# Attention with one fp32 exponential and V stationary in four column groups, four heads at a time

## What was changed

Four heads (a quad) are worked on together. The exponential is taken once, in fp32, 1024 columns at a time. In the value product the values (128 keys x 32) are stationary in fp32, and the exponentials move, 512 columns; the four heads' outputs go to partitions 0, 32, 64 and 96 of one bank. A second product with masks gives the denominators in the other bank. The context comes out turned, and GpSimd multiplies it by the turned reciprocals. Maxima are turned and copied once for four heads; those of the first quad are made between the last six chunks of the feed-forward (`EARLY`), those of the next quads between the scores (`AHEAD`).

```diff
+QD = 4
+NQ = H // QD
+STEPS = NQ * TT
+SLOTS = 3
+EARLY = (3, 3, 3, 3, 3, 1)
+AHEAD = (5, 5, 6, 0)
 # GpSimd
-                with pool.Fori(0, H // 2) as q:
...
-                            i = pool.tensor_tensor(phl[:, n, 1, k, :], pf[:, k, :], phl[:, n, 0, k, :], ALU.subtract)
+                for q in range(NQ):
+                    pool.wait_ge(s_cx, b * (2 * NQ) + (2 * q + 2))
+                    pool.wait_ge(s_recb, b * NQ + (q + 1))
+                    pool.tensor_tensor(ctxs, ctxs, recb, ALU.mult)
+                    pool.drain()
+                    pool.tensor_tensor(xnT[:, q, :], ctxs[:, 0, :], ctxs[:, 1, :], ALU.add).then_inc(s_ctx, 1)
 # ScalarE
-                        act.activation(pf[:, k, :], ringB[:, k % R, :], ACT.Exp, scale=exp_scale[:, 0:1])
-                        act.activation(phl[:, n, 0, k, :], ringB[:, k % R, :], ACT.Exp, scale=exp_scale[:, 0:1]).then_inc(sb_free, 1)
+                def exps(q, k):
+                    s = q * TT + k
+                    if s >= SLOTS:
+                        act.wait_ge(s_pv, b * PV_N + pv_done(s - SLOTS))
+                    for i in range(2):
+                        act.wait_ge(sb_full, b * SB_N + (2 * s + i + 1))
+                        act.activation(pe_exp[:, s % SLOTS, 2 * i:2 * i + 2, :],
+                                       (ringB, ringT)[i], ACT.Exp, scale=exp_scale[:, 0:1]).then_inc(sb_free, 1)
+                def context(q, part):
...
+                    act.activation(ctxs[:, part, :], ringO[:, 0, :], ACT.Copy).then_inc(s_cx, 1)
 # TensorE
+                if c >= NC - len(EARLY):       # in prepare, and so in the feed-forward's chunks
+                    e = c - (NC - len(EARLY))
+                    for m in range(sum(EARLY[:e]), sum(EARLY[:e + 1])):
+                        pe.wait_ge(sa_free, b * SA_N + (SA_A + m + R))
+                        pe.wait_ge(pt_free, b * PT_N + (PT_Q + m // (2 * TT) + 2))
+                        max_scores(m, 0)
-                def weigh(h, n):
...
-                    for tt in range(TT):
-                        for k in range(TT):
-                            for l in range(2):
-                                pe.matmul(ringO[:, 0, tt * VW:(tt + 1) * VW], phl[:, n, l, k, tt * P:(tt + 1) * P],
-                                          vv[:, k, bass.ds(h, 1), :], ...)
-                        for l in range(2):
-                            i = pe.matmul(ringO[:, 1, tt * VW:(tt + 1) * VW], phl[:, n, l, TT - 1, tt * P:(tt + 1) * P],
-                                          vd[:, bass.ds(h, 1), :], ...)
+                def column(bank, j):
+                    return ringO[j * HD:(j + 1) * HD, bank, :]
+                def weigh(q, k):
...
+                    for j in range(QD):
+                        h = q * QD + j
+                        pe.matmul(column(0, j), vf[:, k, h * HD:(h + 1) * HD], pe_exp[:, s % SLOTS, j, :],
+                                  start=(k == 0), stop=(k == TT - 1))
+                    for j in range(QD):
+                        e = pe.matmul(column(1, j), den_sum[:, k // (TT - 1), :], pe_exp[:, s % SLOTS, j, :],
+                                      start=(k == 0), stop=(k == TT - 1))
+                    e.then_inc(s_pv, 1)
+                def weigh_dca(q):
...
+                    for j in range(QD):
+                        e = pe.matmul(column(0, j), vdf[:, h * HD:(h + 1) * HD], pe_exp[:, (q * TT + TT - 1) % SLOTS, j, :],
+                                      start=True, stop=True)
+                for q in range(NQ):
+                    for k in range(TT):
+                        scores(q, k)
+                        if q < NQ - 1:
+                            ahead(q + 1, k)
+                        if k == 0 and q > 0:
+                            weigh(q - 1, TT - 1)
+                        if k == 1 and q > 0:
+                            weigh_dca(q - 1)
+                        if k > 0:
+                            weigh(q, k - 1)
+                    if q < NQ - 1:
+                        turn_max(q + 1)
-                turn_ctx(0) ...                # four turns of the context, with ScalarE's copies
 # VectorE
-                    split_values(...)          # the values in three bf16 parts
-                def lows(h, n): ...            # low parts of two key tiles
-                def sum_parts(h): ...          # then divide, both
+                def denominators(q):
+                    dve.wait_ge(s_pv, b * PV_N + (q * PVS + TT))
+                    dve.transpose(den_t[:, 0, :], ringO[:, 1, :]).then_inc(s_den, 1)
+                    dve.reciprocal(rec, ...)
+                    for part in range(2):
+                        dve.tensor_copy(den_t[:, part, :], rec[:, :, part:part + 1].broadcast_to([P, S // HD, HD]))
+                    dve.transpose(recb, den_t).then_inc(s_recb, 1)
```

More of the change, by code:

```diff
@@ L56 @@
 CODE = 2.0 ** 14
-PR = TT
 NV = 1 + TT // 2
@@ L77 @@
 TP_M = 0
-TP_C = TP_M + H
-TP_L = TP_C + TT
+TP_L = TP_M + NQ
 TP_N = TP_L + 2 * TT
@@ L84 @@
 SA_N = SA_O + R
-SB_O = TT * H
+STEPS = NQ * TT
+SLOTS = 3
+SB_O = 2 * STEPS
 SB_N = SB_O + TT - R
+PVS = TT + 1
+PV_N = NQ * PVS
+EARLY = (3, 3, 3, 3, 3, 1)
+AHEAD = (5, 5, 6, 0)
 def block_kernel(nc, x, ctx, g_xattn, g_ffn, Wq, bq, Wk, bk, Wv, bv, Wkv_dca, bkv_dca, qn_w, qn_b,
@@ L152, in block_kernel @@
         qkT = sb("qkT", [P, 2, H, S], F16)
[L153 to L161, removed]
+        vf = sb("vf", [P, TT, D], F32)
+        vdf = sb("vdf", [P, D], F32)
+        den_sum = sb("den_sum", [P, R, HD], F32)
+        pmx = sb("pmx", [P, QD * TT, S // DCA], F32)
+        mneg = sb("mneg", [P, QD * TT, 2], F16)
+        pe_exp = sb("pe_exp", [P, SLOTS, QD, S], F32)
+        rec = sb("rec", [P, S // HD, 2], F32)
+        ctxs = sb("ctxs", [P, 2, S], F32)
         gl = sb("gl", [P, R, S], F32)
@@ L169, in block_kernel @@
         xhl = ihl
+        phl = pe_exp[:, 0:R, :, :].rearrange("p r k t -> p (r k t)").bitcast(F16).rearrange(
+            "p (r l k t) -> p r l k t", r=R, l=2, k=TT)
+        pf = pe_exp[:, R, :, :]
+        den_t = gl
+        recb = it
         cen = phl[:, :, :, :, :].rearrange("p r l k t -> p (r l k t)").bitcast(F32).rearrange(
@@ L211, in block_kernel, with pv_done @@
         ringOb = ringO[:, :, :].bitcast(BF16)
+        ringA16 = ringA[:, :, :].rearrange("p a t -> p (a t)").bitcast(F16)
+        def pv_done(s):
+            return (s // TT) * PVS + s % TT + (2 if s % TT == TT - 1 else 1)
         s_init = sem("s_init")
@@ L249, in block_kernel @@
         s_mneg = sem("s_mneg")
-        s_pl = [sem("s_pl_pool"), sem("s_pl_dve")]
         s_pv = sem("s_pv")
-        s_of = sem("s_of")
+        s_cx = sem("s_cx")
+        s_den = sem("s_den")
+        s_recb = sem("s_recb")
         s_ctx = sem("s_ctx")
@@ L440, in inverse_root @@
                 pool.tensor_tensor(v, v, mhalf[:, 0:n], ALU.pow).then_inc(s_rstd, 1)
-            pool.sem_inc(s_pl[0], 1)
             inverse_root(rstd[:, :], TT, 1)
             def batch(b, last):
-                with pool.Fori(0, H // 2) as q:
-                    for n in range(2):
-                        for k in range(2):
-                            pool.wait_ge(sb_free, b * SB_N + q * (2 * TT) + (n * TT + k + 1 + R))
-                            i = pool.tensor_tensor(phl[:, n, 1, k, :], pf[:, k, :], phl[:, n, 0, k, :], ALU.subtract)
-                        i.then_inc(s_pl[0], 1)
+                for q in range(NQ):
+                    pool.wait_ge(s_cx, b * (2 * NQ) + (2 * q + 2))
+                    pool.wait_ge(s_recb, b * NQ + (q + 1))
+                    pool.tensor_tensor(ctxs[:, :, :].rearrange("p a t -> p (a t)"), ctxs[:, :, :].rearrange("p a t -> p (a t)"),
+                                       recb[:, :, :].rearrange("p a t -> p (a t)"), ALU.mult)
+                    pool.drain()
+                    pool.tensor_tensor(xnT[:, q, :], ctxs[:, 0, :], ctxs[:, 1, :], ALU.add).then_inc(s_ctx, 1)
                 for tt in range(0, TT, 2):
@@ L615, in batch @@
[L615 to L627, removed]
@@ L628, in batch, with maxima @@
-                exps(H - 1, 1)
-                turned_ctx(2)
-                turned_ctx(3)
+                def maxima(q):
+                    tp_wait(TP_M + q)
+                    act.activation(qT[QW:KW, q * QD:(q + 1) * QD, :].rearrange("p h t -> p (h t)"),
+                                   ringA16[QW:KW, :], ACT.Copy).then_inc(tp_free, 1)
+                def exps(q, k):
[4 more added lines that the diff above has]
+                        act.wait_ge(sb_full, b * SB_N + (2 * s + i + 1))
+                        act.activation(pe_exp[:, s % SLOTS, 2 * i:2 * i + 2, :].rearrange("p j t -> p (j t)"),
+                                       (ringB, ringT)[i][:, :, :].rearrange("p j t -> p (j t)"), ACT.Exp,
+                                       scale=exp_scale[:, 0:1]).then_inc(sb_free, 1)
@@ new lines, in context @@
+                def context(q, part):
```

(195 more changed lines are left out.)

72 lines of the change are left out of this document (7 added, 65 removed).

## The program it belongs to

```python
q = _ln((x @ Wq + bq).reshape(b, s1, H, HD), qn_w, qn_b)
kv = concat([y_main @ Wk + bk, y_main @ Wv + bv]).reshape(b, s2, H, 2 * HD)
k, v = _ln(kv[..., :HD], kn_w, kn_b), kv[..., HD:]
ctx = softmax(q @ k.T * SCALE) @ v            # per head, 496 keys
ctx_dca = softmax(q @ k_dca.T * SCALE) @ v_dca  # per head, 16 keys
ctx = ctx + ctx_dca
x = x + tanh(g_xattn[0]) * (ctx @ Wo + bo)
x = x + tanh(g_ffn[0]) * ffn(layernorm(x))
```

## The kernel as it stood

| | before |
|---|---|
| time, median of 3 runs (lowest to highest) | 2037.89 us (2036.14 to 2040.53) |
| profiled execution: its own time, span | one of 2040.53, 2037.89, 2036.14 us (not marked which), 2039.8 us |
| TensorE matmul busy | 1719.4 us (84%) |
| VectorE busy | 966.6 us (47%) |
| ScalarE busy | 843.5 us (41%) |
| GpSimd busy | 326.9 us (16%) |
| TensorE clock, mean of the span | 0.878 |

### Profiler output for the unedited kernel

How to read it: one execution, slowest core, us unless ns; L and a number is a source line. 1 busy time by engine, 2 the same in 40 slices (tenths; PEclk the granted TensorE clock), 3 DMA queues, 4 the chain that set the end, 5 groups by cost and what they waited for, 6 DMA issues and landing times.

```text
span 2039.8 us, 30597 instructions
## 1 busy us (share of the span) xinstructions
PE 1719.4 (84%) x9560; PEld 879.0 (43%) x9560; DVE 966.6 (47%) x1899; ACT 843.5 (41%) x1296; POOL 326.9 (16%) x290
## 2 busy tenths in 40 slices
PE   1543667789999977889999977799999977799998
PEld 1321334544444434534444434444444445444443
DVE  4999868743452057633451068632541178610101
ACT  3996277622123247522223257431223277422222
POOL 1000013211111123211111123111111123111111
PEclk8555967789999977889999977889999967899999
DMA  7784100012223320022222220022233210023332
GB/s 240 261 271 152 42 1 0 1 47 80 75 93 93 94 89 0 1 62 78 78 92 95 83 84 0 1 78 78 67 104 93 72 68 0 1 88 100 100 108 87
DMA packets 82399, 161.08 MB, mean 79 GB/s; under 512 B 13728, under 2 KB 32672, under 8 KB 82304
## 3 DMA queue, kind: packets, MB, share of 16 engines
q1 hardware_dynamic: 82304, 159.84, 24.5%
HBM read 130.45 MB, written 29.36 MB: 78 GB/s over the span
## 4 chain that ended last, share of the span: by engine, by line
issue 68%; PE 19%; POOL 8%; ACT 2%; DVE 1%; POOLq 1%; DVEq 0%; ACTq 0%; PEldq 0%
PE ringB L908 9%; POOL phl L450 4%; POOL ihl L457 3%; PE ringO L918 2%; PE ringT L918 2%; PE ringO L821 2%; ACT phl L613 1%; PE ringA L755 1%; PE ringA L769 1%; PE ringA L780 1%; ACT pf L612 1%; PE ringB L810 0%; PE ringO L825 0%; DVE pmx L1222 0%; POOL rstd L440 0%
## 5 line engine op out<-in xcount | busy, mean ns | idle before, releaser
L908 PE MATMUL ringB<-xT,wgu 128*128 128x512 f16 x3072 | 693.0, 383 | 3.5 <-ACT xT L640 3.5
L908 PEld LDWEIGHTS ringB<-xT,wgu 128*128 128x128 f16 x3072 | 302.5, 99 | 372.3 <-issue 15.8
L1345 DVE SCALAR_TENSOR_TENSOR it<-ringB,mu,gl 128x512 f32<-128x512 f32 x128 | 96.1, 751 | 764.5 <-PE ringB L908 763.7
L457 POOL TENSOR_TENSOR ihl<-it,ihl 128x512 f16<-128x512 f32 x128 | 159.5, 1246 | 972.9 <-ACT ihl L659 972.9
L655 ACT ACTIVATE gl<-ringB,dg 128x512 f32<-128x512 f32 x128 | 88.0, 687 | 369.5 <-PE ringB L908 369.3
L612 ACT ACTIVATE pf<-ringB,exp_scale 128x512 f32<-128x512 f32 x256 | 179.4, 701 | 122.6 <-PE ringB L810 122.6
L450 POOL TENSOR_TENSOR phl<-pf,phl 128x512 f16<-128x512 f32 x128 | 147.7, 1154 | 439.5 <-ACT phl L613 439.2
L659 ACT ACTIVATE ihl<-it 128x512 f16<-128x512 f32 x128 | 80.6, 630 | 332.4 <-DVE it L1345 332.4
L1222 DVE TENSOR_REDUCE pmx<-ringA 128x32 f32<-128x512 f32 x256 | 164.0, 684 | 74.7 <-PE ringA L780 73.2
L918 PE MATMUL ringO<-wdn,ihl 128*128 128x512 f16 x768 | 186.6, 379 | 0.3 <-POOL ihl L457 0.3
L918 PE MATMUL ringT<-wdn,ihl 128*128 128x512 f16 x768 | 186.6, 379 | 0.0
(11 more groups left out here) (195 smaller groups left out, 1782.3 us busy)
## 6 DMA issues: line engine op xcount, KB each, us to landing
wgu<-wscratch SPq DMA_DIRECT2D x128, 512.0 KB, 4.0
wdn<-wscratch SPq DMA_DIRECT2D x128, 256.0 KB, 2.7
wscratch<-xnT SPq DMA_DIRECT2D x32, 512.0 KB, 2.9
wscratch<-xnT SPq DMA_DIRECT2D x32, 256.0 KB, 2.2
phl<-L_ffn_gate_W_packed_dram SPq DMA_DIRECT2D x32, 128.0 KB, 2.7
phl<-n_L_ffn_up_W_packed_dram SPq DMA_DIRECT2D x32, 128.0 KB, 2.8
xn<-in_x_dram SPq DMA_DIRECT2D x4, 1024.0 KB, 5.2
x_sb<-in_x_dram SPq DMA_DIRECT2D x4, 1024.0 KB, 5.4
```

Source lines behind the costliest of these rows:

```text
L457: pool.tensor_tensor(ihl[:, n, 1, :], it[:, n, :], ihl[:, n, 0, :], ALU.subtract).then_inc(s_il, 1)
L908: i = pe.matmul(ringB[:, m, :], w[:, wl, m, k, :], xT[:, xl, k, :], start=(k == 0 and e == 0), stop=(k == KT - 1 and e == 2))
L1345: dve.scalar_tensor_tensor(it[:, n, :], ringB[:, 1, :], mu[:, bass.ds(c, 1)], gl[:, n, :], ALU.mult, ALU.mult).then_inc(s_it, 1)
```

## Forecast, written ahead of the run

TensorE was taken to become the limit: 30 us against 28.6 per four heads, 22 us slower over 16 sets, plus 22 us for maxima in the feed-forward, less 7 us for turns: 2075 us, range 1935 to 2180.

## On the chip

New time over old: 1.0093, so slower.

| | before | after |
|---|---|---|
| time, median (lowest to highest) | 2037.66 us (2036.14 to 2040.53, 4 runs) | 2058.22 us (2055.22 to 2059.05, 4 runs) |
| ratio to before, 95% interval | | 1.0093 [1.0079, 1.0108] |
| profiled execution: its own time, span | not marked, 2039.8 us | 2058.27 us, 2056.5 us |
| TensorE clock, mean of the span | 0.878 | 0.875 |

The kernel became 0.9% slower by this ratio (20.6 us between the medians). Part 1 of the page of the kernel after shows how little that says of the engines: VectorE, ScalarE and GpSimd lost 200, 166 and 88 us of work, TensorE none.

A forecast was written before the change was run, and what follows sets the result against it.

The forecast's parts named there:

- The sign: Whole kernel: slower, with chance 0.52, against faster 0.44 and same 0.04.
- The price of the fp32 products: Attention's value and denominator products: second record overlaps the next group's first, 36 x 0.46 = 16.7 us per four heads.
- four groups side by side: Attention's 36 fp32 products: 8.3 us instead of 16.7, four heads 22 us, kernel near 1950 us; no separate chance given.
- full-clock prices: Attention's products on TensorE: f16 scores, 28 at 0.226 us, 6.3 us; fp32 products from the projection's 0.93 us each.
- The waits in the attention: TensorE per four heads: maxima at VectorE's 0.684 us a tile and the wide copy, 5 us of waiting.
- The attention as a whole: Four heads on TensorE take 30 us against 28.6 before, 22 us slower over 16 sets.
- The maxima in the feed-forward: First four heads' maxima in the feed-forward, TensorE waiting for each reduction: about 15 x 0.5 x 3 = 22 us.
- The ends: End of the attention stage: roughly as long, GpSimd's multiplication replacing the context's turns, 7 us taken off.

## Review

### Why the direction was right, and the terms behind it were not

The forecast was 2075 us, 37 us slower; measured were 2058.22 us, 20.6 us slower. The sign and the rough size came out by luck: the attention became 60 us shorter than forecast and what stands outside of it 40 us longer, and the two errors cancelled for the greater part.

**The main cause.** The kernel is slower because the score products for the maxima, now made for four heads at once, stand in a row in TensorE's order, each waiting until VectorE has reduced a bank (0.69 us), with independent products behind them. Moved between those products, with no work added or taken away, the kernel took 1914.8 us instead of 2058.2. Of these 143 us, the place in the feed-forward alone gave 21.0, the place in the attention alone 118.8. Not all of the waiting is for the reduction itself: in a middle set of four heads 3.0 of the 4.9 us was a single wait, while VectorE made the denominators of the four heads before, which stand ahead of the reduction in its order.

**The price of the fp32 products.** The forecast let one record of a product overlap the first record of the next column group's, 0.46 us a product and 16.7 us for the 36 of four heads. This step failed: four column groups run fully side by side, four products in 0.89 us at the full clock, 0.22 us each. With most value products put into one group alone, four took 3.6 us, and the kernel 2180.9 us. The forecast had named four groups side by side as the way to a faster kernel, with 1950 us. They did run side by side, and the kernel was not faster: at the low clock told of below the 36 products took 13.4 us and not 8.3, which is 82 us over the kernel, and the terms outside of the attention came to 40 us more than forecast.

**The clock.** The forecast set every new product at full-clock prices (0.226 us for an f16 product, from the feed-forward's rows), though the attention's granted clock was 0.76. In the kernel after it was 0.72. Products behind a row of waits ran at a granted clock of 0.50, four in 1.71 us. So the 36 products took 13.4 us per four heads (95.4 + 94.5 + 24.0 us busy in the whole kernel, over 16 sets of four), between 8.0 us at the full clock (36 x 0.22) and the 16.7 us forecast. In the first attention, 110.6 us with 89.7 us busy became 79.7 us with 68.5 us busy once the order of the attention was changed, with the same 423 records: 21.2 of the 30.9 us are the faster clock, 9.7 us the waits themselves. This split is read from the two traces; a run that changes the clock and leaves the waits was not made.

**The waits in the attention.** Forecast were 5 us per four heads, for the maxima at VectorE's pace and the wide copy of the maxima together; in a middle set TensorE was idle 7.7 of 34.2 us, 4.9 of them for the maxima and 2.0 for the copy. The forecast had seen the mechanism, and its size roughly, but neither VectorE's denominators in the way nor the half clock of the products that follow the waits. The attention as a whole was forecast 22 us longer over the kernel and was 38 us shorter from the first to the last fp32 exponential. Of these 60 us, 53 are the cheaper products (16.7 - 13.4 us in 16 sets); the rest is not broken down.

**The maxima in the feed-forward.** Forecast 22 us, measured 30.0 us in three batches. The mechanism was right: each second and third product of a chunk waited 0.79 us, and with the products between the down products instead, 8.0 us of the 10.0 us a batch came back. In a row at the start of the attention they cost nearly as much (the kernel took 2049.1 us): in the kernel before, only one head's maxima stood ahead of the attention, and here it is four heads'.

**The ends.** The end of the attention stage was forecast roughly as long, with 7 us taken off for the turns of the context. Instead the first batch began 8.4 us later, the way from the feed-forward to the next exponentials cost 7.1 us more, and the way from the last fp32 exponential to the feed-forward 9.9 us more. On the way to the next exponentials the wide copy of the maxima takes 1.87 us, where one head's took 0.59; the rest of these terms stays open. So the missed terms outside of the attention came to about 40 us (54.6 us measured there, 15 us forecast), and the attention's to 60 us the other way.

### What to carry to other kernels

When a change makes work in larger batches, look at where an engine's program has the first instruction that waits for another engine, and put instructions that wait for nothing between the ones that do: here that was worth 143 us without changing any work. Ask also what else the other engine has to do first. Price a stage by the clock that its own rows show, and compare the busy time and the granted clock of the same records in two traces: here 21.2 of 30.9 us came back as a faster clock and only 9.7 as shorter waits. Small stationary operands (32 columns) of several heads are worth putting into separate column groups: four products took 0.89 us, and in one group 3.6 us.

### What the runs showed of the hardware

Four fp32 products with 32 stationary columns each, in four column groups, took 0.89 us at full clock, as long as one with 128 columns (0.93 us). Such products did not hold the clock down: with the score products moved between them, the granted clock of a middle set of four heads was 1.00.

With value products in one column group, products that stand later in the program, for the denominators and in other column groups, started ahead of the last value record, at 354.39 against 354.81 us:

```profile
354.39 0.63 PE L839 MATMUL ringO<-pe_exp,den_sum 128*32 128x512 f32 x3
354.81 0.59 PE L836 MATMUL ringO<-pe_exp,vf 128*32 128x512 f32 x1
```

So, by these records, three products of free column groups started ahead of a product whose group was taken, though they stand behind it in the program.
